# The Gram matrix's diagonal blocks: one cross product and its transpose in place of two cross products

### What is the reference?

```python
def _knn_indices(xyz, k):
    sq = jnp.sum(xyz * xyz, axis=1)
    d2 = sq[:, :, None] + sq[:, None, :] - 2.0 * jnp.einsum('bdn,bdm->bnm', xyz, xyz)
    _, idx = jax.lax.top_k(-d2, k)
    return idx
...
for i in range(NUM_BLOCKS):
    shortcut = points
    p = _lrelu(points)
    g = _group_point(p, idx_t)
    c = jnp.einsum('oi,bin->bon', w_center[i], p)
    gn = jnp.einsum('oi,bikn->bokn', w_neighbor[i], g)
    points = (c + gn.sum(axis=2)) / (K + 1.0) + shortcut
```

### What does the change do?

In batches 1 to 7 the hi·lo and lo·hi products leave out the 128 columns of the strip's diagonal block. The hi·lo product of that block is summed on its own in psK1 over the 11 full tiles (cross_block), copied by ScalarE to an f16 tile (cross_out), and added to the strip as itself and as its transpose by two products with the identity (close_strip). The close comes behind the graph product that follows the part in which the strip ends, or ahead of the next strip's cross product if that comes first. The weights by which the strips are cut into parts change too, and conversions of the next ctx wait for the cross products in place of the strips.

```diff
-        cost = [KC - k for k, i in work]
+        cost = [3 * KC - 3 * k - 2 + (TILES - 1) * (i == TILES - 1) for k, i in work]
...
+        def strips_read(eng, c):
+
+            if isinstance(c, int) and c == 1:
+                eng.wait_ge(strip_done, KC)
+            elif not isinstance(c, int) or c > 1:
+                eng.wait_ge(cross_done, c * KC - KC)
...
+            def cross_out(b, k):
+                sc.wait_ge(cross_done, b * KC - KC + k + 1)
+                sc.activation(cross[:, k % 2, :], psK[1][:, k * P:k * P + P], ACT.Copy).then_inc(cross_ready, 1)
...
+                    open_strip = None
                     for j, part in enumerate(strip_parts):
                         for k, i0, i1 in part:
                             if i1 == TILES:
-                                strip_out(b, k)
+                                if open_strip is not None:
+                                    strip_out(b, open_strip)
+                                cross_out(b, k)
+                                open_strip = k
+                        if j == 0:
+                            continue
                         if j == 1:
                             adjacency(b - 1, 0)
                         if j % 2 == 1:
                             graph(b - 1, j // 2)
                         if j == 1:
                             adjacency(b - 1, 1)
+                        if open_strip is not None:
+                            strip_out(b, open_strip)
+                            open_strip = None
...
-            def strip(b, k, i0, i1):
+            def strip(b, k, i0, i1, whole):
...
                     for j, (left, right) in enumerate(((ctx_hi, ctx_hi), (ctx_hi, ctx_lo), (ctx_lo, ctx_hi))):
-                        last = nc.tensor.matmul(strip_banks[k % 2][:, 0:D - k * P], left[:, c, k * P:k * P + P], right[:, c, k * P:D],
+                        n0 = P if j and not whole else 0
+                        if k * P + n0 == D:
+                            continue
+                        last = nc.tensor.matmul(strip_banks[k % 2][:, n0:D - k * P], left[:, c, k * P:k * P + P], right[:, c, k * P + n0:D],
                                                 start=i + j == 0, stop=False)
-                if i1 == TILES:
+                if i1 == TILES and whole:
                     last.then_inc(strip_done, 1)
+
+            def cross_block(b, k, tiles_before):
+
+                if k == 0:
+                    pe.wait_ge(k_ready, tiles_before * 2)
+                else:
+                    pe.wait_ge(cross_ready, b * KC - KC + k)
+                for c in range(TILES - 1, 0, -1):
+                    last = nc.tensor.matmul(psK[1][:, k * P:k * P + P], ctx_hi[:, c, k * P:k * P + P], ctx_lo[:, c, k * P:k * P + P],
+                                            start=c == TILES - 1, stop=c == 1)
+                last.then_inc(cross_done, 1)
+
+            def close_strip(b, k):
+
+                pe.wait_ge(cross_ready, b * KC - KC + k + 1)
+                nc.tensor.matmul(strip_banks[k % 2][:, 0:P], ident_16[:], cross[:, k % 2, :], start=False, stop=False)
+                nc.tensor.matmul(strip_banks[k % 2][:, 0:P], cross[:, k % 2, :], ident_16[:], start=False, stop=True).then_inc(strip_done, 1)
...
                     for j, part in enumerate(strip_parts):
                         for k, i0, i1 in part:
-                            strip(b, k, i0, i1)
+                            strip(b, k, i0, i1, False)
+                            if i1 == TILES:
+                                if open_strip is not None:
+                                    close_strip(b, open_strip)
+                                cross_block(b, k, before + n)
+                                open_strip = k
...
                         (graph_u, graph_r)[(j - 1) % 2](b - 1, (j - 1) // 2)
                         if j == 1:
                             adjacency(b - 1, 1)
+                        if open_strip is not None:
+                            close_strip(b, open_strip)
+                            open_strip = None
```

More of the change, by code:

```diff
@@ L137, in xattn_graph_kernel @@
         adjT = sb("adjT", [P, KC, D], F16)
+        cross = sb("cross", [P, 2, P], F16)
         pts = sb("pts", [L, D])
@@ L210, in xattn_graph_kernel @@
         strip_done = sem("strip_done")
+        cross_done = sem("cross_done")
+        cross_ready = sem("cross_ready")
         maxT_done = sem("maxT_done")
@@ L514, in convert @@
             def convert(c, loads):
-                if not isinstance(c, int) or c > 0:
-                    sc.wait_ge(strip_done, c * KC)
+                strips_read(sc, c)
                 for o in loads:
@@ L687, in convert @@
             def convert(c):
-                if not isinstance(c, int) or c > 0:
-                    v.wait_ge(strip_done, c * KC)
+                strips_read(v, c)
                 for o in range(2):
@@ L1062, in strip @@
                         last = nc.tensor.matmul(strip_banks[k % 2][:, 0:D - k * P], tail_side[0][0:STACK, k * P:k * P + P],
-                                                tail_side[1][0:STACK, k * P:D], start=False, stop=True)
+                                                tail_side[1][0:STACK, k * P:D], start=False, stop=whole)
                         continue
                     for j, (left, right) in enumerate(((ctx_hi, ctx_hi), (ctx_hi, ctx_lo), (ctx_lo, ctx_hi))):
-                        last = nc.tensor.matmul(strip_banks[k % 2][:, 0:D - k * P], left[:, c, k * P:k * P + P], right[:, c, k * P:D],
+                        n0 = P if j and not whole else 0
+                        if k * P + n0 == D:
+                            continue
+                        last = nc.tensor.matmul(strip_banks[k % 2][:, n0:D - k * P], left[:, c, k * P:k * P + P], right[:, c, k * P + n0:D],
                                                 start=i + j == 0, stop=False)
-                if i1 == TILES:
+                if i1 == TILES and whole:
                     last.then_inc(strip_done, 1)
+            def cross_block(b, k, tiles_before):
[11 more added lines that the diff above has]
+                nc.tensor.matmul(strip_banks[k % 2][:, 0:P], cross[:, k % 2, :], ident_16[:], start=False, stop=True).then_inc(strip_done, 1)
             wn = len(w_banks)
@@ L1084, in weights @@
                     last.then_inc(wt_done, 1)
-            strip(0, 0, 0, TILES // 2)
+            strip(0, 0, 0, TILES // 2, True)
             pe.wait_ge(mask_step, 4)
@@ L1090, in _ @@
             nc.tensor.matmul(psB[0:1, 0:nm], any_row[:], ident[0:nm, 0:nm], start=True, stop=True).then_inc(lively_done, 1)
-            strip(0, 0, TILES // 2, TILES)
+            strip(0, 0, TILES // 2, TILES, True)
             pe.wait_ge(mask_col_ready, 1)
@@ L1096, in _ @@
             for k in range(1, KC):
-                strip(0, k, 0, TILES // 2)
+                strip(0, k, 0, TILES // 2, True)
                 if k == 2:
@@ L1103, in _ @@
                     x_turned(0)
-                strip(0, k, TILES // 2, TILES)
+                strip(0, k, TILES // 2, TILES, True)
                 if k == KC - 1:
@@ L1211, in body @@
                             adjacency(b - 1, 1)
+                        if open_strip is not None:
+                            close_strip(b, open_strip)
+                            open_strip = None
                 pe.wait_ge(row_max_ready, before + n)
-                pe.wait_ge(k_ready, (before + n) * 2)
+                if first:
+                    pe.wait_ge(k_ready, (before + n) * 2)
+                else:
+                    pe.wait_ge(cross_ready, b * KC)
                 nc.tensor.transpose(psK[1][0:NH, 0:L], row_max[:], ident[0:L, 0:L]).then_inc(maxT_done, 1)
```

### What does the profiler show before the change?

The page is one execution under the profiler, slowest core; times in us unless marked ns, Lnnn a source line. Parts: engine busy times, 40 slices in busy tenths (PEclk is TensorE's granted clock), DMA queues, the critical chain, the costliest instruction groups (busy, mean ns, idle before and its releaser), DMA issues.

```text
span 582.5 us, 14912 instructions
## 1 busy us (share of the span) xinstructions
PE 528.5 (91%) x5480; PEld 391.4 (67%) x5481; DVE 411.7 (71%) x843; ACT 239.7 (41%) x447; POOL 205.1 (35%) x214
## 2 busy tenths in 40 slices
PE   2698889999899999999989998999899989999876
PEld 0387767667687677766766676757675767767555
DVE  3867885866877655486688768875888589755544
ACT  0246448413664217732264126421652167414421
POOL 9800123815170022371527243633454254301000
PEclk9999989999999999999999999999999999999869
DMA  7930003120312000302030303030303030000000
GB/s 250 328 132 3 1 1 106 30 109 17 107 31 106 0 0 14 105 30 106 14 105 28 108 14 105 28 108 6 113 28 108 0 119 16 0 1 15 1 0 15
DMA packets 18659, 35.08 MB, mean 60 GB/s; under 512 B 1660, under 2 KB 1760, under 8 KB 18636
## 3 DMA queue, kind: packets, MB, share of 16 engines
q1 hardware_dynamic: 18636, 34.78, 18.2%
HBM read 33.14 MB, written 1.64 MB: 60 GB/s over the span
## 4 chain that ended last, share of the span: by engine, by line
PE 62%; DVE 17%; issue 13%; POOL 5%; DVEq 2%; ACT 1%; POOLq 0%
PE psS L1066 10%; PE psK L1066 10%; PE psB L1047 8%; PE psK L1161 5%; PE psA L1035 4%; PE psK L1170 3%; POOL ctx_lo L427 3%; DVE tile_max L837 3%; PE psS L1302 2%; PE psS L1256 2%; DVE marked L921 2%; DVE near L915 2%; PE psK L1268 2%; PE psS L1191 1%; PE psA L1222 1%
## 5 line engine op out<-in xcount | busy, mean ns | idle before, releaser
L427 POOL TENSOR_TENSOR ctx_lo<-ctx,ctx_hi 128x512 f16<-128x512 f32 x90 | 110.5, 1262 | 0.0
L1066 PE MATMUL psK<-ctx_hi 128*128 128x256 f16 (+1 forms) x176 | 58.1, 330 | 14.7 <-POOL ctx_lo L427 14.6
L488 POOL TENSOR_TENSOR diag<-strip,ident_half 128x128 f32<-128x128 f32 x32 | 17.7, 559 | 148.8 <-ACT strip L547 148.8
L1066 PE MATMUL psK<-ctx_lo,ctx_hi 128*128 128x256 f16 (+1 forms) x176 | 57.9, 329 | 0.0
L1066 PE MATMUL psK<-ctx_hi,ctx_lo 128*128 128x256 f16 (+1 forms) x176 | 57.8, 329 | 0.0
L555 ACT ACTIVATE u_hi<-psA 128x400 f16<-128x400 f32 x28 | 14.1, 504 | 99.6 <-PE psA L1035 99.5
L775 DVE TENSOR_TENSOR u_lo<-psA,u_hi 128x400 f16<-128x400 f32 x28 | 16.1, 575 | 47.2 <-ACT u_hi L555 47.2
L648 ACT ACTIVATE probs<-psS,mask_cur 128x400 f32<-128x400 f32 x72 | 40.0, 595 | 12.9 <-PE psS L1260 12.9
L498 POOL TENSOR_TENSOR rstd<-moments,power 100x1 f32<-100x1 f32 x8 | 4.4, 554 | 112.7 <-DVE moments L943 112.7
L1066 PE MATMUL psS<-ctx_hi 128*128 128x128 f16 (+1 forms) x176 | 43.8, 273 | 0.0
L1066 PE MATMUL psS<-ctx_hi,ctx_lo 128*128 128x128 f16 (+1 forms) x176 | 43.8, 272 | 0.0
(11 more groups left out here) (279 smaller groups left out, 1397.5 us busy)
## 6 DMA issues: line engine op xcount, KB each, us to landing
ctx<-in_ctx SPq DMA_DIRECT2D x23, 768.0 KB, 4.8
ctx<-in_ctx SPq DMA_DIRECT2D x7, 512.0 KB
xq<-in_x SPq DMA_DIRECT2D x8, 200.0 KB
xr<-in_x SPq DMA_DIRECT2D x8, 200.0 KB
out<-pts SPq DMA_DIRECT2D x8, 200.0 KB
ctx<-in_ctx SPq DMA_DIRECT2D x21, 72.0 KB
k_stash<-in_L_xattn_Wq SPq DMA_DIRECT2D x1, 1024.0 KB, 9.7
k_stash<-in_L_xattn_Wk SPq DMA_DIRECT2D x1, 1024.0 KB, 11.9
```

The lines of the kernel that those rows point to most:

```text
L427: pool.tensor_tensor(ctx_lo[0:rows, i + t, :], landing(c, o)[0:rows, t, :], ctx_hi[0:rows, i + t, :], ALU.subtract).then_inc(lo_ready, 1)
L488: pool.tensor_tensor(diag[:, i * P:i * P + P], strips[i][:, 0:P], ident_half[:], ALU.mult).then_inc(diag_ready, 1)
L1066: last = nc.tensor.matmul(strip_banks[k % 2][:, 0:D - k * P], left[:, c, k * P:k * P + P], right[:, c, k * P:D], start=i + j == 0, stop=False)
```

### How long did it take before?

| what | value |
|---|---|
| median of three runs | 581.74 us |
| profiled execution's own time | 584.27 us |
| its span | 582.5 us |
| granted TensorE clock, mean | 0.985 |
| TensorE matmul busy | 528.5 us (91%) |
| VectorE busy | 411.7 us (71%) |
| ScalarE / GpSimd busy | 239.7 / 205.1 us |

### Faster or slower?

The kernel now needs 1.4% more time.

The changed kernel takes 591.29 us (median of six runs, 589.89 to 593.33) against 583.12 us of the kernel before in the same comparison: ratio 1.0141, 95% interval 1.0104 to 1.0178, so slower by 8.2 us. It does less work on TensorE's path and is slower all the same. The profiled execution after is the slowest of the six, with the lowest mean clock (the others: 0.974 to 0.980).

What follows compares the result with a forecast made beforehand. TensorE was taken as the limit where the change acts. Five batches were to gain 2.0 - 0.8 - 1.1 = 0.1 us and two 0.9 us, together 2 us or 0.3%, giving 580 us, range 576 to 584.5.

Steps and rivals of the forecast that it cites:

- the work saved ahead of the first graph product: Seven row tiles before that product hold 14 saved blocks, 0.8 us; in about five batches this only lengthens the lre wait.
- Columns price the strips: Gram stage on TensorE: 0.056 us per 128 columns; 36 blocks fewer, 2.0 us a batch, 14 us in seven batches.
- The last strip closed behind the last graph product: Before the sum over diag: matmul drain, eviction and diag wait in turn, an estimated 1.1 us per batch, nothing absorbing it.
- Thin parts uncovering the chain through pts and lre: From graph_r to the next graph_u: slower side, a further 0.5 us in three places of each batch, giving 590 us.
- a gain of 0.1: Net per batch in five batches: 2.0 us saved, less 0.8 for the wait and 1.1 for the late close.
- the 0.9 us forecast for such batches: Net gain claimed for each of the two batches outside the five whose lre wait was to grow.

### Why the prediction missed

**Main cause.** The prediction was 580 us with a range of 576 to 584.5; the kernel took 591.29 us against 583.12, 1.4% slower. The main cause is TensorE's granted clock. In each of batches 3 to 6 the wait ahead of the first graph product grew from 1.3 to 2.0 us, and 1.7 us after it ended the clock fell from 2.4 to 1.2 GHz for 3.4 us. The stage with such a fall, from the first graph product to the sum over diag, took 26.79 us. The same code without a fall took 25.11 us, both in batch 2 of the changed kernel and in batch 4 once the wait was filled. That is 1.7 us in four batches, 6.7 of the 9.2 us between the two profiled spans, the one after being of the slowest of six runs.

**It is the idle time, not the new code.** The kernel before, with only those diagonal columns left out that stand ahead of the wait, got slower: 586.89 against 582.48 us. Four useless products in the wait brought it back to 583.63 us. The changed kernel with the same four products took 588.22 us. The same products put at the changed kernel's other new wait left it at 591.42 us (four runs), with three of the four falls. A DMA burst lies at the place of the fall, 361 GB/s in batch 4, but in the kernel before the clock stayed up in the same burst (340 GB/s), and one fall elsewhere had no DMA beside it.

The Trainium skill, in "TensorE: Matmul & The Clock Gate", section "What's actually happening", says that a gate sets the array's clock by how busy TensorE has lately been, with the two levels 1.2 and 2.4 GHz. The traces here agree: a window cut to the fall shows 0.50, those on either side of it 1.00, and the falls came behind idle time.

**The step that failed.** The prediction saw that the work saved ahead of the first graph product would turn into waiting, 0.8 us a batch, and said that "in about five batches the wait only grows". It booked a longer wait as free. The wait did grow by about that, from 1.3 to 2.0 us, but a longer wait cost 1.7 us of slower matmuls after it. The sum had no term for the clock, although the profile before showed the granted clock at 0.8 and 0.6 in two of its last three slices, where TensorE's busy share had dropped too.

**The terms of the sum.**

- Columns price the strips: right. 128 columns cost 0.054 to 0.058 us after as before, and the strips behind the first graph product became 1.0 us a batch shorter (batch 2: 13.4 to 12.4 us, by distances between matmul starts, without the stacked last tiles), where 1.2 was reckoned.
- The last strip closed behind the last graph product, so that the sum over diag must wait: right in kind, and the step in front of that sum takes 1.06 us in place of 0.09, where 1.1 was estimated.
- Thin parts uncovering the chain through pts and lre, which was the slower side at 0.5 us in three places: right in kind and much smaller. The graph_u products and the gaps at them grew by 0.2 us a batch in all.
- So, without falls, the stage is 25.11 us against 24.99, where a gain of 0.1 was forecast. Batch 2 has no wait ahead of its first graph product. From sum to sum it took 76.9 against 77.0 us, so the 0.9 us forecast for such batches shrank to 0.1.
- Not foreseen: the first subtraction of the neighbour search took 1.33 us in place of 0.82 in the batches compared. With it, the stretch from the sum over diag to the output product grew from 15.94 to 16.09 us. What lengthened that subtraction was not tested.

**What is left.** The clock does not carry all of it. Between the sums over diag of batches 1 and 7 the changed kernel took 7.5 us more than the one before (399.7 against 392.2 us). The four falls are 6.7 of them, which leaves 0.8 us. The changed kernel with useless products in all three waits agrees: it had no fall there and was 2.8 us behind, of which about 2.1 us are the products where there is no wait to take them up (four of them 0.5 us each in batches 2 and 7, six of them 1.2 us in batch 2). The other 1.7 us of the 9.2 lie outside this stretch, mostly in the first 82 us, where the profiled kernel after was at half the clock for 10.2 us and the one before for 3.4 us. Runs of the kernel before and after with the same mean clock, 0.980, took 586.7 us (mean of three) and 589.9 us (one run), which would leave 3 us. But the mean clock is a loose measure, since a fall costs between nothing and 1.7 us by its place. So some 1 to 3 us are left for the new waits and what else the change brought. How much falls to each is not settled: building the last strip whole was meant to take the wait for diag away, but GpSimd's two diag operations then took 2.09 us beside VectorE's conversion, and the wait stayed. Nor is it settled why a wait is sometimes followed by a fall and sometimes not. TensorE waits about 1.8 us for VectorE's reciprocals in batches 1 and 3 to 6. No fall followed that wait in the kernels before and after, and two did once the first wait was filled. So the length of a wait alone does not decide.

### What carries over to other kernels?

Work taken off TensorE ahead of a wait that another engine sets saves nothing, and it can cost: where TensorE already idles, price the longer idle time at a fall of the clock as well, and look for the granted clock in the windows behind the wait. A fall cost 1.7 us where TensorE set the pace for its whole length, and nothing where a later wait took it up. Before cutting work, ask whether the cut part stands ahead of or behind the stage's last wait; where it stands ahead, move work that is needed into the gap. Compare kernels by where their granted clock fell, and not by its mean alone: at a mean of 0.977 the changed kernel took 590.7 and 591.1 us, and with the four useless products 588.2 us (mean of six runs).

### What did the runs show of the hardware?

- At one and the same place small differences in idle time decide. In batches 3 to 6 a wait of 0.7 to 1.3 us ahead of the first graph product was never followed by a fall in the profiled runs (0 of 20), and one of 2.0 us was in 10 of 12 batches (4, 3 and 3 of 4 in the three kernels that had it). The fall began 1.6 to 1.7 us after the wait ended in the changed kernel, 0.1 us after it with the products ahead of the sum over diag, and 0.5 to 1.0 us after it in the kernel before with columns left out.
- The kernel before spreads by its clock: of 25 runs ten with a mean granted clock of 0.991 took 581.7 us, three with 0.980 took 586.7 us (means). Falls in the first 82 us and in the last 40 us differ between the profiled runs, though all eight kernels have the same code there.
- GpSimd's diag on 128x128 took 0.46 us alone and 1.0 us beside VectorE's conversion of 128x1536 elements. The Trainium skill, in "SBUF — State Buffer", section "SBUF: two separate sides", says that VectorE and GpSimd share a port pair under an exclusive lock, which VectorE takes for an instruction in a two-port mode or with two inputs in SBUF. The longer diag beside the conversion agrees with it in kind; that the lock is the cause was not tested.
